# One core, a two-layer perceiver: the stretch ahead of the first attention in another order, and three smaller edits

## The chip, the cores and the metric

One core of one Trainium2 chip runs the whole program in one launch. The metric is device microseconds (us), median of several runs; lower is better. Engines: PE (TensorE matmul, PEld its weight loads), DVE (VectorE), ACT (ScalarE), POOL (GpSimd), SP (SyncE, which here only issues DMAs).

## The reference, cut to what matters

Eight sequences of 64 tokens of 128 numbers (512 rows) pass six layers, each added to the residual `x`:

```
L0 xattn: q = (LN(LN(x))*gamma + beta) Wq, k, v = context Wkv (16 heads of 64), masked softmax, Wo
L0 attn : linear attention (relu q, k)        L0 ffn: quantized gate / up / down
L1 xattn: cross-attention, no mask            L1 attn: Laplacian attention
L1 ffn  : router, 8 experts of width 512 (at most 160 rows each) and a shared one
```

The context is 8 x 1601 keys of 96 numbers; one mask row set of 64 x 1601 serves L0 xattn. With these inputs the first 1152 keys (9 chunks of 128) are masked for all rows and the mask is the same in every row, which the kernel finds out at run time.

## The kernel before, in words

**Tiling.** Cross-attention folds the key weights into the queries (`Ah` = Wq Wk^T by head) and the value weights into the output (`Bp` = Wv Wo), so keys and values are the context itself, once transposed (`ctxTh` + `ctxTl`, float16 high and low part, keys as columns) and once as it lies (`ctxNh`, `ctxNl`). Scores are computed chunk by chunk (128 keys x 1024 query rows), three matmuls for high and low parts; ACT takes the exponential and its float16 high part, DVE the low part, PE multiplies with the context. A step is one chunk of one sequence.

**Two versions of the first attention.** `att0` goes over all 13 chunks of a sequence (104 steps), `att0s` over the last 4 (32 steps, "tail"). A flag made from the mask decides. `either` (L674 to L681) has each of the five engines wait for the flag, load it into a register (L677) and branch: `att0` stands in the If body, `att0s` in the Else body behind it. These inputs take `att0s`.

**Before the first attention.** SP issues all loads on one queue: x, the constants `cf`, Wq, Wk, Wv, Wo, small vectors, mask, then the context tails of the 8 sequences (two DMAs each) with `ch` (float16 constants) after the first, then rows of constants for `ctxTh` and `Qh`, then the mask row (`maskb`, L934) which waits for DVE. PE (from L1411) transposes Wq and Wk (L771), multiplies them by head (L788), transposes the 8 context tails (L1424), makes a bias row (`gp`, L1430), transposes the vectors (L1432) and Wv (L771), checks that mask rows do not differ (L1439), transposes the flag column (L1442) and the normalized rows (L725), and only then reaches the branch. DVE does two layer norms (`dve_ln`, L704 to L714, each waiting for a power on POOL, L720), copies the products, takes the flag from the mask (L1132 to L1154).

**Queries** (`pe_queries`, L822 on). For each of 16 heads PE computes the query (L838, two records a head), ACT copies the high part (L862), DVE takes the low part (L875). After every odd head from the third on, PE computes scores of a block of rows for the largest score (L418) and DVE reduces them (L431). In `att0s` PE also makes the four Wv Wo products (L792) after heads 6, 8, 10 and 12, which ACT copies (L820). Then DVE rounds the maxima (L559), PE transposes them (L331), DVE writes them into `Qh` (L538), and the scores begin (L348 to L350). SP waits for the last product (`abs` at 8), then branches and loads the head keys (L666) that POOL splits while the attention runs.

**After the first attention** PE multiplies with `Bp` (L403), ACT copies (L743), PE transposes back (L738) and transposes weights of the next layer (L725); 15 matmuls on constants (`pe_busy`, L764) follow while DVE and POOL do the next layer norm.

**Experts.** Chunk k of 36: PE multiplies (L1607 to L1609), ACT takes relu (L1115), DVE splits into float16 high and low (L1369, L1371), PE multiplies out two chunks later (L1619 to L1621). Every fourth chunk DVE picks the chosen rows (L1381) and POOL adds them to the total (L1017).

Of the kernel before, what the change touches and what calls it, by code (L numbers as in the profile page):

```python
# [27 lines left out]
P = 128  # L28
# [48 lines left out]
H_ID, H_ONES, H_TRI, H_DIFF, H_NEG, H_IND, H_ROW = np.cumsum([0, 128, 128, 128, S, CD, 512]).tolist()  # L77
# [46 lines left out]
def perceiver(nc, a, out):  # L124
    ctx = ExitStack()
    with ctx:
# [107 lines left out]
        BVO = [6, 8, 10, 12]  # L234
# [198 lines left out]
        def pe_attention(pe, t):  # L433
            if t is att0:
                pe_absorb(pe, "w0", 1, (bank(2), bank(3)))
                pe.wait_ge(sem("abs"), 8)
                pe_heads(pe, t)
            pe_queries(pe, t)
            pe.wait_ge(sem("ql"), HEADS + (HEADS // 2 if t is att1 else 0))
# [22 lines left out]
            pe_heads_out(t, ready[1]).then_inc(sem("heads_p"), 1)  # L462

# [32 lines left out]
        def act_attention(act, t):  # L496
            if t is att0:
                act_products(act, "w0", range(4, 8), (bank(2), bank(3)))
# [74 lines left out]
        def dve_attention(dve, t):  # L573
            if t is att0:
                dve_heads(dve, t)
            dve_queries(dve, t)
            dve_round(dve, t, 0)
# [122 lines left out]
        def dve_ln(dve, tag, src, ready):  # L700
# [10 lines left out]
            nc.vector.tensor_scalar(ve[:, :], mv[:, :, 1], LN_EPS, None, ALU.add).then_inc(sem("ln_var"), 1)  # L711
            dve.wait_ge(sem("ln_rstd"), nth(tag))
# [48 lines left out]
        def pe_busy(o, n):  # L761

            for _ in range(n):
                nc.tensor.matmul(o, ident16, ch[:, 0:HALF], start=True, stop=True)  # L764
# [51 lines left out]
        def dve_absorb(dve):  # L816
            copy_absorb(dve, range(4), lambda o, i, f: nc.vector.tensor_scalar(o, i, f, None, ALU.mult), "w0", [bank(k) for k in range(4, 8)])
# [4 lines left out]
        def pe_queries(pe, t):  # L822
# [7 lines left out]
            for h in range(HEADS):  # L830
                if h >= 4:
# [12 lines left out]
                if t is att0s and h in BVO:  # L844

                    pe_absorb(pe, "w0", 1, MISC, [BVO.index(h)])
# [7 lines left out]
        def act_queries(act, t):  # L854
# [5 lines left out]
            for h in range(HEADS):  # L860
                act.wait_ge(sem("q"), 16 * t.layer + h + 1)
                nc.scalar.activation(q_view(Qh, h), bank(h % 4)[0:CD, :].rearrange("p (b s) -> p b s", b=B), ACT.Copy)\  # L862
                    .then_inc(sem("qh"), 1)
                if t is att1 and h % 2 == 0 and h:
                    low(h - 1)
                if t is att0s and h in BVO:
                    act_products(act, "w0", [4 + BVO.index(h)], MISC)
# [3 lines left out]
        def dve_queries(dve, t):  # L871
            for h in range(HEADS):
                if t is not att1 or h % 2 == 0:
                    dve.wait_ge(sem("qh"), 16 * t.layer + h + 1)
                    nc.vector.tensor_tensor(q_view(Ql, h), bank(h % 4)[0:CD, :].rearrange("p (b s) -> p b s", b=B),  # L875
                                            q_view(Qh, h), ALU.subtract).then_inc(sem("ql"), 1)
                if h % 2 and h > 1:
# [4 lines left out]
        def load_absorb(eng, tag, wq, wk, wv, wo):  # L882

            eng.dma_start(Wq, wq).then_inc(sem(tag + "_wqk"), 16)
            eng.dma_start(Wk[0:CD, :], wk).then_inc(sem(tag + "_wqk"), 16)
            eng.dma_start(Wv[0:CD, :], wv).then_inc(sem(tag + "_wvo"), 16)
# [25 lines left out]
        def _(sp):  # L912
            sp.dma_start(xs[:, :, :], a["x"].rearrange("b s d -> (b s) d").rearrange("(t p) d -> p t d", p=P))\
                .then_inc(sem("x_in"), 16)
            sp.dma_start(cf[:, :], a["cf"]).then_inc(sem("cf"), 16)
            load_absorb(sp, "w0", a["L0_xattn_Wq"], a["L0_xattn_Wkv"][:, 0:1024], a["L0_xattn_Wkv"][:, 1024:2048],
                        a["L0_xattn_Wo"])
# [790 lines left out]
```

## Time and profile before

| what | value |
|---|---|
| three runs | 699.39, 702.76, 704.51 us (median 702.76) |
| the profiled execution | 698.2 us, span 696.4 us, so 1.8 us lie outside the span |
| busy share | PE 90%, DVE 75%, ACT 59%, POOL 12% |
| mean granted TensorE clock | 0.972 |
| HBM read | 16.02 MB, 23 GB/s over the span |

A busy PE is not PE at its peak; what a stage costs is read from the chain of waits and from the stage's own window. The granted clock has two levels, 1.00 (2.4 GHz) and 0.50 (1.2 GHz).

### The profile page before, as it was taken

How to read it: one execution, taken by the hardware profiler on the slowest of the kernel's cores; microseconds unless marked ns; L12 is line 12 of the kernel's file. 1: busy time of each engine (PE TensorE's matmuls, PEld its weight loads, DVE VectorE, ACT ScalarE, POOL GpSimd, SP SyncE). 2: the span in 40 equal slices, each digit the busy share in tenths (PEclk: the TensorE clock that was granted, in tenths of full speed). 3: DMA queues.
4: the chain of work that ended last, by engine and by line, in shares of the span. 5: the costliest groups of instructions: out<-in, count | busy, mean ns of one | idle time of the engine just before them, and what ended most of it. 6: DMA issues, size and time to landing. Idle time of an engine off the chain costs nothing.

```text
span 696.4 us, 13722 instructions
## 1 busy us (share of the span) xinstructions
PE 624.2 (90%) x5681; PEld 389.2 (56%) x5681; DVE 525.5 (75%) x836; ACT 411.3 (59%) x515; POOL 81.3 (12%) x87
## 2 busy tenths in 40 slices
PE   3496999999989779899999999999999999889996
PEld 3342566666657444366666666666666666544332
DVE  5465888786445767799898989989898855267997
ACT  2342867788313425566777777777777787613553
POOL 3703920000010000000000000000000000920121
PEclk9698999999999999999999999999999999999999
DMA  9304300000130000000000000000000001700000
GB/s 248 49 0 102 99 5 2 1 2 2 50 107 0 1 0 1 0 2 1 2 1 2 2 1 2 1 2 1 2 1 3 1 2 43 232 0 2 0 1 16
DMA packets 25687, 17.21 MB, mean 25 GB/s; under 512 B 14084, under 2 KB 23556, under 8 KB 25604
## 3 DMA queue, kind: packets, MB, share of 16 engines
q1 hardware_dynamic: 25621, 16.30, 9.0%
q8 instruction: 46, 0.75, 0.5%
q14 instruction: 20, 0.16, 0.1%
HBM read 16.02 MB, written 0.26 MB: 23 GB/s over the span
## 4 chain that ended last, share of the span: by engine, by line
PE 60%; DVE 24%; issue 5%; ACT 5%; SPq 3%; DMA 2%; POOL 0%; DVEq 0%; ACTq 0%
PE PS L348 7%; PE PS L349 7%; PE PS L350 7%; PE PS L323 6%; DVE Pl L525 6%; PE PS L363 5%; PE PS L367 5%; PE PS L365 5%; PE PS L838 4%; DVE mx L533 3%; PE PS L403 2%; DVE Ql L1371 2%; DVE pool L569 2%; DVE Qh L538 1%; DVE mx L431 1%
## 5 line engine op out<-in xcount | busy, mean ns | idle before, releaser
L525 DVE TENSOR_TENSOR Pl<-pool,Ph 128x1024 f16<-128x1024 f32 (+1 forms) x136 | 167.0, 1228 | 31.7 <-ACT Ph L480 31.0
L533 DVE TENSOR_REDUCE mx<-PS 128x1 f32<-128x401 f32 (+1 forms) x272 | 152.6, 580 | 36.4 <-PE PS L323 34.8
L471 ACT ACTIVATE pool<-PS 128x1024 f32<-128x1024 f32 (+1 forms) x136 | 139.0, 1022 | 60.3 <-PE PS L350 57.4
L480 ACT ACTIVATE Ph<-pool 128x1024 f16<-128x1024 f32 (+1 forms) x136 | 143.7, 1056 | 45.5 <-PE PS L367 43.8
L363 PE MATMUL PS<-ctxNh,Ph 128*128 128x97 f16 (+1 forms) x1088 | 158.5, 206 | 11.9 <-DVE pool L569 8.8
L367 PE MATMUL PS<-ctxNh,Pl 128*128 128x97 f16 (+1 forms) x1088 | 158.2, 207 | 0.0
L365 PE MATMUL PS<-ctxNl,Ph 128*128 128x96 f16 (+1 forms) x1088 | 157.7, 205 | 0.0
L363 PEld LDWEIGHTS PS<-ctxNh,Ph 128*128 128x128 f16 (+1 forms) x1088 | 106.0, 97 | 33.7 <-issue 13.9
L365 PEld LDWEIGHTS PS<-ctxNl,Ph 128*128 128x128 f16 (+1 forms) x1088 | 105.8, 97 | 13.7 <-issue 0.2
L348 PE MATMUL PS<-Qh,ctxTh 104*128 104x512 f16 (+3 forms) x272 | 105.0, 386 | 1.5 <-DVE Qh L538 1.3
L367 PEld LDWEIGHTS PS<-ctxNh,Pl 128*128 128x128 f16 (+1 forms) x1088 | 105.7, 97 | 0.0
L349 PE MATMUL PS<-Ql,ctxTh 96*128 96x512 f16 (+1 forms) x272 | 104.5, 384 | 0.0
L350 PE MATMUL PS<-Qh,ctxTl 96*128 96x512 f16 (+1 forms) x272 | 103.8, 382 | 0.0
L323 PE MATMUL PS<-ctxTh,Qh 96*128 96x401 f16 (+1 forms) x272 | 92.2, 339 | 5.1 <-DVE Qh L538 2.5
L323 PEld LDWEIGHTS PS<-ctxTh,Qh 96*128 96x128 f16 (+1 forms) x272 | 26.2, 96 | 36.4 <-DVE mx L533 10.4
L350 PEld LDWEIGHTS PS<-Qh,ctxTl 96*128 96x128 f16 (+1 forms) x272 | 27.4, 101 | 33.1 <-issue 1.5
L838 PE MATMUL PS<-rows,pool 128*96 128x512 f32 x64 | 33.5, 623 | 6.1 <-issue 5.4
L1006 POOL MEMSET Ql<- 128x512 f32 x1 | 0.5, 524 | 328.1 <-ACT pool L471 328.1
L1115 ACT ACTIVATE Ql<-PS,vcol 128x512 f32<-128x512 f32 x36 | 24.7, 687 | 22.3 <-PE PS L1609 16.1
L764 PE MATMUL PS<-ch 128*128 128x512 f16 x150 | 37.7, 402 | 0.0
L348 PEld LDWEIGHTS PS<-Qh,ctxTh 104*128 104x128 f16 (+3 forms) x272 | 27.2, 100 | 17.1 <-DVE Qh L538 2.2
L349 PEld LDWEIGHTS PS<-Ql,ctxTh 96*128 96x128 f16 (+1 forms) x272 | 27.6, 101 | 11.0 <-issue 1.3
(256 smaller groups left out, 810.3 us busy)
## 6 DMA issues: line engine op xcount, KB each, us to landing
pool<-in_ctx_dram SPq DMA_DIRECT2D x8, 432.0 KB, 3.8
ctxTh<-in_L_ffn_w_dram SPq DMA_DIRECT2D x12, 256.0 KB, 5.5
pool<-in_ctx_dram SPq DMA_DIRECT2D x8, 144.0 KB
pool<-in_L_xattn_Wq_dram SPq DMA_DIRECT2D x2, 512.0 KB, 4.4
pool<-in_L_xattn_Wo_dram SPq DMA_DIRECT2D x2, 512.0 KB, 8.0
ctxTl<-in_L_ffn_w_dram SPq DMA_DIRECT2D x4, 256.0 KB, 6.2
pool<-in_L_xattn_Wkv_dram SPq DMA_DIRECT2D x2, 384.0 KB, 7.2
ch<-in_ch_dram SPq DMA_DIRECT2D x1, 552.0 KB, 7.5
```

The source lines that it names most:

```text
L323: ins = nc.tensor.matmul(o[:, 0:n], Qh[0:t.mrows, b * ROWS + j * P:b * ROWS + (j + 1) * P], ctxTh[0:t.mrows, b * KPAD + k0:b * KPAD + k0 + n],
L348: nc.tensor.matmul(o, ctxTh[0:t.krows, at], Qh[0:t.krows, q], start=True, stop=False)
L349: nc.tensor.matmul(o, ctxTh[0:CD, at], Ql[0:CD, q], start=False, stop=False)
L350: ins = nc.tensor.matmul(o, ctxTl[0:CD, at], Qh[0:CD, q], start=False, stop=t.mask != "full")
L363: nc.tensor.matmul(o, Ph[0:n, q], ctxNh[0:n, at:at + CD + 1], start=(i == 0 and j % 4 == 0), stop=False, skip_group_check=True)
L365: nc.tensor.matmul(o[:, 0:CD], Ph[0:n, q], ctxNl[0:n, at:at + CD], start=False, stop=False, skip_group_check=True)
L367: ins = nc.tensor.matmul(o, Pl[0:n, q], ctxNh[0:n, at:at + CD + 1], start=False, stop=(i == t.n - 1), skip_group_check=True)
L471: nc.scalar.activation(P32[0:n, at], PS[0:n, at], ACT.Exp).then_inc(t.sem("exp"), 1)
L480: nc.scalar.activation(Ph[0:n, at], P32[0:n, at], ACT.Copy).then_inc(t.sem("p_high"), 1)
L525: nc.vector.tensor_tensor(Pl[0:n, at], P32[0:n, at], Ph[0:n, at], ALU.subtract).then_inc(t.sem("p_low"), 1)
L533: nc.vector.tensor_reduce(mx[:, b % 2, k:k + 1], o[:, 0:t.slices[k % t.ns][1]], X, ALU.max)\
L838: nc.tensor.matmul(bank(h % 4)[0:CD, :], Ah[:, h, :], yT[:, :], start=True, stop=True)\
```

## The change

1. **Loads.** SP issues x, the 128 identity columns of `cf`, Wq, Wk, the tails of sequences 0 and 1, Wv, Wo, the constant rows, the other tails, then the rest of `ch` and `cf`. Mask, 64 columns of `ch`, and the vectors are issued by ACT. The bias row's trip through DRAM comes after the head loads.
2. **Constant matmuls first.** DVE fills part of `Ph` with ones, PE runs 24 matmuls of 512 columns on it before it waits for the weights.
3. **Flag.** DVE's mask operations stand in the two waits of the layer norms; PE's check, the vectors, the rows and the flag's transpose stand among the Wq Wk products; POOL's memsets come before its powers.
4. **Among the queries.** Context tails, Wv transposes, Wv Wo products and the bias row are 15 "extras", one after each of the heads 0 to 14, on two banks in turn (`att0` does them before its queries).
5. **Branch.** `att0s` is now the If body, `att0` the Else body behind it; PE's output transposes and the weight transposes after the attention stand inside the body; the 15 matmuls on constants after them are gone.
6. **Before the first scores** `att0s` gets the 6 and 5 matmuls on constants that the second cross-attention already has.
7. **Experts.** The seven additions to the total move from POOL to DVE, behind the split of every fourth chunk.

```diff
         def pe_attention(pe, t):
+            if t is not att1:
+                pe.wait_ge(sem("yT0"), 1)
             if t is att0:
-                pe_absorb(pe, "w0", 1, (bank(2), bank(3)))
-                pe.wait_ge(sem("abs"), 8)
+                ...
             pe_queries(pe, t)
+            if t is not att1:
+                pe.wait_ge(sem("ch"), 16)
+                pe.wait_ge(sem("ctx_tl"), B)
+                pe.wait_ge(sem("gp"), 1)
             pe.wait_ge(sem("ql"), HEADS + (HEADS // 2 if t is att1 else 0))
             if t is att1:
                 pe.wait_ge(sem("ql_act"), HEADS // 2)
+            if t is not att0:
                 pe_busy(bank(0), 6)
             pe_misc(pe, t, ("shift", 0, 0))
-            if t is att1:
+            if t is not att0:
                 pe_busy(bank(0), 5)
+        def pe_first(pe, t):
+            pe_attention(pe, t)
+            pe.wait_ge(sem("small"), 16 * 4)
+            pe_rows_out(pe, "a0", 1)
+            pe.wait_ge(sem("mid"), 16 * 5)
+            pe_rows_T(pe, sraw, bank(2), sem("sT"))
 ... either
-            with eng.If(v > 0):
+            with eng.If(v < 1):
+                run(eng, att0s)
+            with eng.Else():
                 run(eng, att0)
-            with eng.Else():
-                run(eng, att0s)
+        EXTRAS = [("ctx", 0), ("ctx", 1), ("wt", 0), ("wt", 1), ("wvo", 0), ("ctx", 2), ("wvo", 1), ("ctx", 3),
+                  ("wvo", 2), ("ctx", 4), ("wvo", 3), ("ctx", 5), ("ctx", 6), ("ctx", 7), ("gp", 0)]
+        def pe_extra(pe, i):
+            what, b = EXTRAS[i]
+            o = MISC[i % 2]
+            if i >= 2:
+                pe.wait_ge(*extra_read(i - 2))
+            else:
+                pe.wait_ge(sem("abs"), 3 + i)
+            if what == "ctx":
+                pe.wait_ge(sem(f"tail{b // 2}"), 64)
+                ... (four transposes, then ACT's ctxTh and DVE's ctxTl)
+            elif what == "wt":
+                pe.wait_ge(sem("w0_wvo"), 32)
+                pe_weights_T(pe, "w0", [MISC.index(o) + 6], first=4 + b)
+            elif what == "wvo":
+                pe_absorb(pe, "w0", 1, [o] * 4, [b])
+            else: ... (bias row)
 ... pe_queries
+                if t is not att1 and h in (0, 8):
+                    pe.wait_ge(sem("abs"), 2 + h // 4)
                 nc.tensor.matmul(bank(h % 4)[0:CD, :], Ah[:, h, :], yT[:, :], start=True, stop=True)\
                     .then_inc(sem("q"), 1)
+                if t is att0s and h < len(EXTRAS):
+                    pe_extra(pe, h)
+                if t is not att1 and h == 3:
+                    pe.wait_ge(sem("ones_rows"), 48)
+                    pe.wait_ge(sem("ctx_th"), 2)
 ... DVE
+            nc.vector.memset(Ph[:, 0:HALF + P], 1.0).then_inc(sem("warm"), 1)
+            dve_ln(dve, "l0a", xs, (sem("x_in"), 16), mask_row)
+            dve_ln(dve, "l0b", yn, (sem("ln_rows"), nth("l0a")), mask_head)
             ... (flag_d, flag_c)
+            dve_absorb(dve, range(2))
             ... (flag_r, flag_i)
+            dve_absorb(dve, range(2, 4))
 ... DVE, experts
                 split_hidden(k)
+                if k % HC == 3 and k > 2 * HC:
+                    add_chosen(k // HC - 1)
 ... PE
-            pe.wait_ge(sem("cf"), 16)
+            pe.wait_ge(sem("warm"), 1)
+            for _ in range(24):
+                nc.tensor.matmul(bank(3), Ph[:, HALF:HALF + P], Ph[:, 0:HALF], start=True, stop=True)
+            pe.wait_ge(sem("ident"), 16)
             pe.wait_ge(sem("w0_wqk"), 32)
             pe_weights_T(pe, "w0", range(4))
+            ... (mask check), pe_absorb(pe, "w0", 0, AB, range(2)), vectors, rows, flag column
+            pe_absorb(pe, "w0", 0, AB, range(2, 4))
+            either(pe, pe_first)
-            ... (context tails, gp, vectors, Wv, mask check, flag, rows; either; rows out, weights of L0 attn)
-            pe_busy(bank(7), 15)
```

## Rows read from the trace of the kernel before

**Rows 1.** Busy us by stretch: start:end, length, each engine (instructions), granted clock, DMA.
```profile
0.00:9.17 9.17, 0.00 (x0) 0.03 (x1) 3.96 (x22) 1.28 (x1) 1.47 (x10) 1.00 0.79 229
9.17:16.20 7.03, 5.93 (x48) 5.47 (x48) 5.00 (x9) 2.17 (x4) 3.68 (x5) 1.00 1.18 273
16.20:28.28 12.08, 8.21 (x49) 5.53 (x49) 8.31 (x17) 5.25 (x11) 11.49 (x27) 0.78 0.55 88
28.28:33.69 5.41, 0.00 (x2) 0.00 (x1) 0.00 (x0) 0.78 (x1) 2.15 (x6) 0.50 0.05 12
33.69:63.03 29.34, 25.76 (x96) 12.30 (x96) 18.46 (x24) 11.44 (x20) 1.90 (x2) 0.95 0.13 31
63.03:68.39 5.36, 3.11 (x8) 1.10 (x9) 2.94 (x3) 0.00 (x1) 3.35 (x3) 0.58 0.47 108
```

**Rows 2.** Chain that ended last, 25 to 72 us: start, us, what.
```profile
28.28 5.41 issue
33.69 5.12 PE PS L838 x8
...
52.86 0.38 PE PS L418 x2
53.24 0.86 PE PS L838 x2
54.10 1.53 PE PS L792 x12
...
66.16 0.43 PE PS L349
```

**Rows 3.** Timeline, 0 to 64 us: start, us, engine, line, operation [idle before, releaser].
```profile
6.41 1.12 DVE L714 TENSOR_SCALAR rows<-xs,mv,rstd 128x128 f32<-128x128 f32 x4 [1.21 <-POOL rstd L720]
...
9.17 3.22 PE L771 MATMUL PS<-cf,pool 128*128 128x128 f32 x16 [9.17 <-DMA pool<-in_L_xattn_Wkv_dram]
...
10.18 2.94 DVE L714 TENSOR_SCALAR rows<-rows,mv,rstd 128x128 f32<-128x128 f32 x4 [1.13 <-POOL rstd L720]
...
12.97 2.71 PE L788 MATMUL PS<-pool 64*128 64x96 f32 x32 [0.58 <-ACT pool L801]
...
16.19 1.33 DVE L1132 TENSOR_REDUCE flag_c<-Pl 64x1 f32<-64x1152 uint8 x1
...
16.21 0.98 PE L1424 MATMUL PS<-cf,pool 128*96 128x128 f32 x8 [0.53 <-DMA pool<-in_ctx_dram]
...
17.45 1.03 DVE L1133 TENSOR_SCALAR maskb<-Pl 64x1601 f16<-64x1601 uint8 x1
...
28.32 0.78 ACT L1036 ACTIVATE rows<-PS,vcol 128x512 f32<-128x512 f32 x1 [2.23 <-PE PS L725]
...
58.94 1.27 DVE L875 TENSOR_TENSOR Ql<-PS,Qh 96x512 f16<-96x512 f32 x2
```

**Rows 4.** Timeline of PE in the second layer: the same 16 weight transposes.
```profile
212.53 1.70 PE L771 MATMUL PS<-cf,pool 128*128 128x128 f32 x16
```

**Rows 5.** Timeline around SP's own branch, after the last Wv Wo product.
```profile
55.67 0.49 ACT L820 ACTIVATE Bp<-PS 128x384 f32<-128x384 f32 x1 [0.94 <-PE PS L792]
...
57.20 16.59 SPq L666 DMA_DIRECT2D pool<-in_ctx_dram  x5
```

**Rows 6.** Timeline behind the first attention, ACT and PE.
```profile
192.08 0.69 ACT L743 ACTIVATE rows<-PS,vcol 128x512 f32<-128x512 f32 x1 [3.10 <-PE PS L403]
...
193.81 3.40 PE L764 MATMUL PS<-ch 128*128 128x512 f16 x15
...
198.35 0.66 PE L725 MATMUL PS<-cf,rows 128*128 128x128 f32 x4 [1.14 <-DVE rows L714]
```

**Rows 7.** Busy us by stretch in the experts (columns of rows 1).
```profile
642.26:647.86 5.60, 5.60 (x26) 2.33 (x26) 5.18 (x10) 3.34 (x6) 0.00 (x0) 1.00 0.00 0
647.86:684.48 36.62, 34.67 (x152) 13.65 (x151) 34.87 (x55) 20.08 (x31) 8.25 (x6) 1.00 0.00 0
```

**Rows 8.** Single lines in the experts: line, engine, operation, count, ns min/median/max.
```profile
L1017 POOL TENSOR_TENSOR Qh<-Qh x7: 1373/1375/1377, 649.9 to 686.5; 128x512 f32<-128x512 f32 x7
...
L1371 DVE TENSOR_TENSOR Ql<-Ql x36: 691/693/1639, 636.4 to 688.8; 128x512 f16<-128x512 f32 x36
```

More of the change, by code:

```diff
@@ L497, in act_attention @@
             if t is att0:
-                act_products(act, "w0", range(4, 8), (bank(2), bank(3)))
+                for i in range(len(EXTRAS)):
+                    act_extra(act, i)
             act_queries(act, t)
@@ L574, in dve_attention @@
             if t is att0:
+                for i in range(len(EXTRAS)):
+                    dve_extra(dve, i)
                 dve_heads(dve, t)
             dve_queries(dve, t)
+            if t is not att1:
+                dve.wait_ge(sem("cf"), 16)
             dve_round(dve, t, 0)
@@ L763, in pe_busy @@
             for _ in range(n):
-                nc.tensor.matmul(o, ident16, ch[:, 0:HALF], start=True, stop=True)
+                nc.tensor.matmul(o, ident16, ch[:, H_ID:H_ID + HALF], start=True, stop=True)
+        def pe_extra(pe, i):
[7 more added lines that the diff above has]
+                pe.wait_ge(sem(f"tail{b // 2}"), 64)
+                for c in range(TAILS):
+                    _, n = chunk(TAIL0 + c)
+                    ins = nc.tensor.transpose(o[0:CD, c * P:c * P + n], tail_raw[0:n, b, c, :], ident[0:n, 0:n])
+                ins.then_inc(sem("ctx_tp"), 1)
+            elif what == "wt":
[3 more added lines that the diff above has]
+                pe_absorb(pe, "w0", 1, [o] * 4, [b])
+            else:
+                pe.wait_ge(sem("cf"), 16)
+                pe.wait_ge(sem("vecs"), 2 * 16)
+                nc.tensor.matmul(o[0:1, 0:2 * S], emb[:, :], cf[0:BUCKETS, C_ONEHOT:C_ONEHOT + 2 * S],
+                                 start=True, stop=True).then_inc(sem("gp_p"), 1)
@@ new lines, in extra_read, with act_extra @@
+        def extra_read(i):
+            what, b = EXTRAS[i]
+            if what == "ctx":
+                return sem("ctx_tl"), b + 1
+            if what == "wt":
+                return sem("wTs"), 5 + b
+            if what == "wvo":
+                return sem("abs"), 5 + b
+            return sem("gp"), 1
+        def act_extra(act, i):
+            what, b = EXTRAS[i]
+            o = MISC[i % 2]
+            if what == "ctx":
+                at = slice(b * KPAD + TAIL0 * P, b * KPAD + KEYS)
+                act.wait_ge(sem("ctx_tp"), b + 1)
+                nc.scalar.activation(ctxTh[0:CD, at], o[0:CD, 0:KEYS - TAIL0 * P], ACT.Copy).then_inc(sem("ctx_th"), 1)
+            elif what == "wt":
+                act_absorb(act, "w0", {4 + b: 6 + i % 2}, [4 + b])
+            elif what == "wvo":
+                act_products(act, "w0", [4 + b], [o] * 4)
@@ new lines, in dve_extra @@
+        def dve_extra(dve, i):
+            what, b = EXTRAS[i]
+            o = MISC[i % 2]
+            if what == "ctx":
+                at = slice(b * KPAD + TAIL0 * P, b * KPAD + KEYS)
+                dve.wait_ge(sem("ctx_th"), b + 1)
+                nc.vector.tensor_tensor(ctxTl[0:CD, at], o[0:CD, 0:KEYS - TAIL0 * P], ctxTh[0:CD, at],
+                                        ALU.subtract).then_inc(sem("ctx_tl"), 1)
+            elif what == "gp":
+                dve.wait_ge(sem("gp_p"), 1)
+                nc.vector.tensor_scalar(gp[:, :], o[0:1, 0:2 * S], D ** 0.5 * ERF_A, -MU * ERF_A,
+                                        ALU.mult, ALU.add).then_inc(sem("gp"), 1)
```

154 lines of the change are left out of this document (62 added, 92 removed).

## The prediction

> **What bounds the kernel now.** I read the stretches first, then the chain of waits, then the timeline around each wait. PE is busy 90% of the span, but the change touches places where it is not, or where it works at the slow clock. Ahead of the first attention the stretches show four things [rows 1]: 9.17 us in which PE does nothing because the weights have not landed; 19.11 us of prologue (7.03 + 12.08) in which PE works 14.1; 5.41 us in which no engine but POOL and one ACT operation works at all; and 29.34 us of queries. The chain puts the 5.41 us down to "issue" [rows 2]: PE had transposed the rows, ACT's `yT` was written at 28.32 + 0.78 = 29.10 [rows 3], and still the first query starts at 33.69. What lies there in PE's program is the flag's load and the branch over the whole body of `att0`. SP passes a flag's load and a branch over a short body too: its last condition is met at 55.67 + 0.49 = 56.16 and its DMA starts at 57.20 [rows 5], so 1.04 us. The difference, 5.41 against 1.04, I take for the price of a far target.
>
> The clock is the second cost. The 16 weight transposes take 3.22 us at 9.17 and 1.70 in the second layer [rows 3, 4]: the first are slow although the printed level is 1.00 there, so the printed level is no guide before PE has worked. The granted clock falls to 0.50 around the branch and again around the first scores [rows 1], where a 512-column matmul takes 0.43 us [rows 2]; in the block of constant matmuls it takes 3.40 / 15 = 0.23 [rows 6].
>
> The third is in the experts. One expert's period without a POOL addition is 5.60 us, the next six take 36.62, 6.10 each [rows 7]; there DVE's subtraction goes from 0.69 to 1.64 us when POOL's 1.375 us addition runs beside it [rows 8].
>
> **The change, part by part.** The sum is made against the profiled execution, 698.2 us.
>
> *Start of the queries.* The weights land at 9.17 [rows 3]. 656 of 784 constant columns (336 KB) leave the queue ahead of them, 1.5 us at the 229 GB/s of that stretch [rows 1]; mask and vectors (135 KB) now come beside them, 0.6 us back: 8.3. The 24 constant matmuls start at about 1.5 (an estimate: after one fill); the first 3.2 us slow like the transposes, so 8 x 0.43 + 16 x 0.23 = 7.1, until 8.6; all slow they would last until 11.8. Then 16 transposes at 1.70, and ACT's copies (paced at some 0.6 each, four of them) end at 11.4. Half of the Wq Wk products, 2.71 / 2 = 1.36 [rows 3]: 12.8. The vectors and rows (0.2 and 0.66, [rows 6]) until 13.6, if the layer norms are done. They ended at 13.12 [rows 3]; that last step took 2.94 us, the same step before it 1.12, and during the slow one POOL ran its memsets. The memsets move ahead of the powers, but the context split of POOL follows the second power at once; I take the middle, 12.4. The mask's two operations, 1.33 and 1.03 us, stand in the waits for POOL, 1.21 and 1.13 long [rows 3], so DVE loses 0.1, if the mask has landed by 5; that its DMA heads a queue of its own speaks for it. Flag check and flag column 0.2, the other half of the products 1.36: PE is free at 15.2. With a branch like SP's the first query starts at 16.3 instead of 33.69: **-17.4**. Ends: 15.5, and 20.6 with 5.41 for the branch.
>
> The fall-through is what no row shows. The Trainium skill (Runtime: NRT & Kernel Launch, "Instruction fetch mechanics") says that prefetch is sequential and that a taken branch out of the window stalls for a DMA; by that rule the start is spared and the end of the body, a jump over `att0`, stalls in its place, which is the second rival's time; the trace has no jump there to compare.
>
> Nothing else that moved out is late: tails, Wv and Wo are the same bytes, PE had used all of them by 28.28 in the old order [rows 2], and the extras with the last tails come after 35. What is new is PE's wait for the constant rows at head 3, at about 21 us. The mask row is issued behind all of the tails and the rest of the constants; 2.1 + 1.9 + 1.1 MB were moved by 28.28 [rows 1], some 20 us at 250 GB/s, so it lands between 20 and 24: **+0.5** (0 to 3).
>
> *Queries.* PE's work was 16 heads at 0.86, eight maxima at 0.38, four products at 1.53 [rows 2] = 22.9 in 29.34 us. Of the other 6.4, 1.7 are the slow start (four heads 5.12 instead of 3.44), 4.7 waits, most of them DVE's last reductions. The extras add eight contexts at 0.98 / 2 = 0.49 (the row is two sequences), two Wv transposes at 0.42 [rows 3, 4], the bias row at 0.3: 27.9. DVE had 18.46 busy and gets eight subtractions of some 0.6, ACT 11.44 and ten copies of 0.49 [rows 1, 5]: both stay below 32.6, and each extra's bank is read two heads before it is needed. So 27.9 + 4.7 = 32.6 instead of 29.34: **+3.3**.
>
> *First scores.* Six matmuls stand on the chain before the first exponential, 2.56 us slow, 1.3 at full rate: **-1.3**, if the 11 constant matmuls hold the clock; if not, 0. They lie in waits for DVE.
>
> *Behind the attention.* ACT was idle for 3.10 us before L743 [rows 6]; a jump at 5.41 would make it 2.3 late, at 1.04 nothing, and below nothing there is no gain, since the matmul ended that wait. **+0.6**. PE's rows start at 198.35; without the 15 matmuls PE rests 4.4 us before, a rest like that before the first scores, after which the clock was 0.58 on average [rows 1]. The price of such a start is what the first transposes paid, 3.22 - 1.70 = **+1.5** (0 to 3.3).
>
> *Experts.* Six periods go from 6.10 towards 5.60. DVE then has its addition, 0.69, on top of 5.18 busy in 5.60 [rows 7, 8]: 5.87 if nothing overlapped; but where DVE's operations queue they overlap a little, two subtractions of 0.69 take 1.27 [rows 3, 8], which over ten operations gives some 5.4, below PE's 5.60. I take 5.65: 2.7, and 0.4 for the last: **-3.1** (-1.9 to -3.9). POOL has nothing left there to disturb.
>
> The moved bias trip on SP, waited for in the last layers, and the order of columns in `ch` cost nothing: hundreds of us lie between.
>
> Sum: -17.4 + 0.5 + 3.3 - 1.3 + 0.6 + 1.5 - 3.1 = **-15.9**. From 698.2 that is 682.3; the profiled execution was 4.6 below the median of the runs shown, 702.76, and below the fastest of them, so for a median I take 702.8 - 15.9 = **687**. Own range: the ends above give 680 to 693.
>
> **The rivals.**
> - *The start is not spared* (the If body is not what PE has at hand, or the 5.41 us is the load itself): the gain shrinks by 5.41 - 1.04 = 4.4, **691**. For it: no row shows the fall-through. Against: SP's 1.04 contains load and branch. This is also the case in which the swap doesn't do what it says. 12%.
> - *The end pays*: every engine stalls for a far target behind the body, ACT is 2.3 late and PE's slow start costs the full 3.3: 1.7 + 1.8 more, **690.5**. It is what the skill's rule on taken branches asks for. Against: DVE and SP have slack there, and an engine may reach the jump before its last results are in. 12%.
> - *Experts bound by DVE* at 6.1: +3.1, **690**. For it 5.87 by plain addition is already above PE. 5%.
> - *Late mask row*: PE stands at head 3 for 3 us more, and everything is behind it: **690**. 5%.
> - *Slower*: PE runs the queries at the slow clock. With 15 extras, each waiting for a bank read by ACT or DVE, PE's work could come in pieces like those at 63 to 68 us (3.11 of 5.36 busy, clock 0.58 [rows 1]); 27.9 us of work at half rate cost 27.9 more, **715**. It decides from 16 of the 27.9 us on. Against: the same loop with fewer insertions ran at 0.95 [rows 1], and the new one has a larger share of PE work. 6%.
>
> **How the numbers follow.** The forecast has 60%, its time is 687. The range reaches over the first four rivals and the spread of the runs: **679 to 697**; the slow case and some of its neighbours are left out. A measurement here tells 1%, 7.0 us, so faster means below 695.7: all of the forecast but 2 points and most of the four rivals, 0.88; within 1% what is left of them, 0.07; slower 0.05.
>
> **What would show it.** Right: the 24 matmuls end near 8.6 and the weight transposes take 1.7; the first query at 15.5 to 17.5 with an idle of about 1 us before it; 33 us from there to the last reduction; six scores in 1.3 us at clock 1.00; expert periods of 5.6 to 5.7 with no subtraction above 0.75. Wrong: an idle of 4 us or more before the first query; clock 0.50 inside the queries; ACT's L743 operation later against the last product than 0.2 us; a wait of PE for a DMA at head 3. The forecast falls if the queries take over 40 us or start after 21.

## The result, and the profile after

The changed kernel takes 694.12 us (median of 4 runs, 692.33 to 695.61) against 702.49 us of the kernel before in runs beside it (699.39 to 704.51): ratio 0.9884, 95% interval 0.984 to 0.9928, 8.4 us less where 15.9 were forecast. The profiled execution of before was a quick one (698.2), so between the two profiled spans, 696.4 and 692.8, only 3.6 us lie. Five places in the two timelines split them:

| start or end of | before | after | forecast for the stretch | measured |
|---|---|---|---|---|
| first query starts | 33.69 | 16.30 | -17.4 | -17.4 |
| last reduction of the queries ends | 63.03 | 59.85 | +0.5 + 3.3 | +14.2 |
| first exponential starts | 68.39 | 64.05 | -1.3 | -1.2 |
| attention's last division starts | 179.98 | 176.28 | | +0.6 |
| first expert's row starts | 642.26 | 643.21 | +0.6 + 1.5 | +4.7 |
| span ends | 696.4 | 692.8 | -3.1 | -4.6 |

The lines that the middle of the table is read from, first of the kernel before, then of the kernel after (DVE's last reduction of the maxima, ACT's first exponential, DVE's last division of the attention):

```profile
61.93 1.10 DVE L431 TENSOR_REDUCE mx<-PS 128x2 f32<-128x898 f32 x1 [0.72 <-PE PS L418]
...
68.39 1.02 ACT L471 ACTIVATE pool<-PS 128x1024 f32<-128x1024 f32 x1 [8.99 <-PE PS L350]
...
179.98 0.21 DVE L564 RECIPROCAL rinv<-PS 128x8 f32<-128x8 f32 x1 [1.38 <-PE PS L367]
```
```profile
58.75 1.10 DVE L433 TENSOR_REDUCE mx<-PS 128x2 f32<-128x898 f32 x1 [1.09 <-PE PS L420]
...
64.05 1.02 ACT L489 ACTIVATE pool<-PS 128x1024 f32<-128x1024 f32 x1 [8.42 <-PE PS L352]
...
176.28 0.21 DVE L583 RECIPROCAL rinv<-PS 128x8 f32<-128x8 f32 x1 [1.38 <-PE PS L369]
```

The start came as forecast to a tenth. The timeline of the kernel after (start, us, engine, line, operation, idle before and what ended it; SPq is the issuing of SP's transfers), which answers to [rows 2, 3]:

```profile
1.60 7.50 PE L1508 MATMUL PS<-Ph 128*128 128x512 f16 x24 [1.60 <-DVE Ph L1213]
...
9.76 1.73 PE L859 MATMUL PS<-cf,pool 128*128 128x128 f32 x16 [0.66 <-DMA pool<-in_L_xattn_Wkv_dram]
...
13.96 5.66 SPq L1020 DMA_DIRECT2D pool<-in_ctx_dram  x1
...
14.55 1.61 PE L876 MATMUL PS<-pool 64*128 64x96 f32 x16
...
16.30 1.07 PE L928 MATMUL PS<-rows,pool 128*96 128x512 f32 x2
...
24.62 0.79 SPq L1029 DMA_DIRECT2D ctxTh<-maskb  x1
...
28.86 0.93 PE L420 MATMUL PS<-ctxTh,Qh 105*128 105x449 f16 x2 [7.43 <-DMA ctxTh<-maskb]
...
29.59 1.92 PE L928 MATMUL PS<-rows,pool 128*96 128x512 f32 x2
```

The 24 constant matmuls end at 9.10, the weights' transposes run at the fast rate, and next to no branch shows ahead of the first query (PE's work before it ends at 16.16). Then PE stands: the maxima of the first pair of heads wait 7.43 us for the mask row, which SP issued only at 24.62, because it was itself held (5.66 us in one issue). Behind that stand a pair of query matmuls takes 1.92 us instead of 1.07. The stretches of the kernel after (columns of rows 1) show both:

```profile
14.00:17.00 3.00, 2.86 (x23) 2.20 (x24) 2.09 (x7) 1.00 (x2) 1.05 (x3) 1.00 1.25 80
17.00:20.00 3.00, 3.00 (x16) 1.67 (x15) 1.92 (x4) 2.11 (x5) 0.00 (x0) 1.00 1.03 60
...
28.86:36.00 7.14, 7.13 (x18) 3.93 (x19) 1.78 (x2) 1.09 (x2) 4.60 (x12) 0.50 0.00 1
```

From 14 to 20 us the queue moves 60 to 80 GB/s with its engines fully busy, where [rows 1] had 273 on average from 9.17 to 16.20; after the stand PE is busy without a gap, at clock 0.50. In the experts the rows that answer to [rows 7, 8] are better than forecast, a period of 5.60 us for each expert:

```profile
643.21 0.38 PE L1697 MATMUL PS<-Ph,ch 9*128 9x512 f16 x1
...
648.82 0.38 PE L1697 MATMUL PS<-Ph,ch 9*128 9x512 f16 x1
...
654.42 0.38 PE L1697 MATMUL PS<-Ph,ch 9*128 9x512 f16 x1
```

### The profile page after: what moved, and what is told of

The parts are those of the page before. It is cut to its first block, busy times and chain, and to the rows that moved or that the text cites. A ratio compares the mean times of both kernels' runs of the same rounds, so it can differ in the third digit from the quotient of the medians.

```text
span 692.8 us, 13777 instructions
## 1 busy us (share of the span) xinstructions
PE 632.3 (91%) x5701; PEld 393.7 (57%) x5701; DVE 522.3 (75%) x844; ACT 410.7 (59%) x515; POOL 69.7 (10%) x80
## 4 chain that ended last, share of the span: by engine, by line
PE 58%; DVE 17%; issue 6%; ACT 3%; POOL 3%; DMA 1%; SPq 0%; POOLq 0%; DVEq 0%; ACTq 0%
PE PS L350 7%; PE PS L351 6%; PE PS L352 6%; PE PS L325 6%; DVE Pl L544 5%; PE PS L365 5%; PE PS L369 5%; PE PS L367 5%; DVE mx L552 3%; POOL ctxNl L781 2%; PE PS L928 2%; DVE pool L588 2%; PE PS L405 2%; PE PS L1676 1%; PE PS L1688 1%
## 5 line engine op out<-in xcount | busy, mean ns | idle before, releaser
L544 DVE TENSOR_TENSOR Pl<-pool,Ph 128x1024 f16<-128x1024 f32 (+1 forms) x136 | 168.7, 1240 | 30.9 <-ACT Ph L498 30.2
L928 PE MATMUL PS<-rows,pool 128*96 128x512 f32 x64 | 36.5, 660 | 0.8 <-ACT rows L1177 0.7
L350 PEld LDWEIGHTS PS<-Qh,ctxTh 104*128 104x128 f16 (+3 forms) x272 | 27.0, 99 | 15.9 <-DVE Qh L557 1.3
L954 ACT ACTIVATE Qh<-PS 96x512 f16<-96x512 f32 x32 | 19.0, 594 | 28.5 <-PE PS L928 28.5
```

Of the source, the lines that this page charges most:

```text
L350: nc.tensor.matmul(o, ctxTh[0:t.krows, at], Qh[0:t.krows, q], start=True, stop=False)
L544: nc.vector.tensor_tensor(Pl[0:n, at], P32[0:n, at], Ph[0:n, at], ALU.subtract).then_inc(t.sem("p_low"), 1)
```

## The experiments

**Theory T:** the lost gain is the stand for the mask row, and the clock that falls behind it. **Rivals:** the bytes would stop PE in any order; the queries are long of themselves; the clock falls for another reason. Each kernel was timed beside runs of before; medians of different sets differ by up to 2 us for before itself (700.6 to 702.5), so ratios are given, and stages from the profile where less than that counts. A stand is time in which PE waits and does nothing; fillers are matmuls on constants whose results nobody reads; the rows are the three transfers `ones`, `qrows` and the mask row. Theories and rivals with other letters are stated in the expectation that stands ahead of each result.

### The mask row

*Mask row early.* The mask row's wait and transfer move up, directly behind `ones` and `qrows`:

```diff
+                    sp.wait_ge(sem("maskb"), 1)
+                    sp.dma_start(ctxTh[KS:KM, :]..., maskb[0:1, ...]...)
             sp.dma_start(ch[:, S:H_END], a["ch"][:, S:H_END]).then_inc(sem("ch"), 16)
             sp.dma_start(cf[:, P:C_END], a["cf"][:, P:C_END]).then_inc(sem("cf"), 16)
-            sp.wait_ge(sem("maskb"), 1)
-            sp.dma_start(ctxTh[KS:KM, :]..., maskb[0:1, ...]...)
```

> Only the place of one transfer changes: the mask row goes to SP's queue directly behind ones and qrows instead of behind the last twelve tails, ch and cf. Theory T (the gain was lost because PE stood 7.43 us at head 3 for a row that was queued last, and the clock fell to 0.50 behind that stand): PE's wait at head 3 falls from 7.43 to under 2 us, the granted clock stays at 1.00 through heads 4 to 15, the queries take 32 to 34 us instead of 43.55, and the kernel takes 682 to 685 us. Rival A (bytes: the queue is full until 28 us, so the next late transfer, ones and qrows themselves or the tails of sequences 2 and 3 at 23.5 us, stops PE in the same stretch): a wait of 2 to 4 us stays at head 3 or head 5, the clock falls all the same, and the kernel takes 689 to 692 us. Rival B (the queries are long of themselves, since fifteen extra pieces cost more than was counted): the wait goes but the queries still take 39 us or more, 690 us.

Measured: 682.89 us, ratio 0.9729 (0.9681 to 0.9777), as theory T has it; 11.2 us less than the changed kernel. The timeline:

```profile
16.89 1.07 PE L928 MATMUL PS<-rows,pool 128*96 128x512 f32 x2
...
23.07 0.55 PE L420 MATMUL PS<-ctxTh,Qh 105*128 105x449 f16 x2 [1.03 <-DMA ctxTh<-maskb]
23.46 1.02 PE L928 MATMUL PS<-rows,pool 128*96 128x512 f32 x2
...
48.86 1.09 DVE L433 TENSOR_REDUCE mx<-PS 128x2 f32<-128x898 f32 x1 [0.72 <-PE PS L420]
```

Its last reduction ends at 49.95: the queries take 33.1 us, the clock shows 1.00 to the end of them. Rivals A and B fall.

*Warm wait.* The transfers stay late; PE fills the stand:

```diff
                 if t is not att1 and h == 3:
+                    for _ in range(34 if t is att0s else 0):
+                        nc.tensor.matmul(bank(4), Ph[:, HALF:HALF + P], Ph[:, 0:HALF], start=True, stop=True)
                     pe.wait_ge(sem("ones_rows"), 48)
```

> The transfers stay as in the changed kernel; PE runs 34 constant matmuls (7.2 us at 0.21 us each) between head 3's query and its wait for the rows, so that the stand is filled with work but stays as long. It separates the two halves of the loss. Theory T (the wait itself costs 7.4 us, and the fall of the clock behind it another 3 to 4): the first maxima still start at 28.9 us, the clock stays at 1.00 after them, and the kernel takes 690 to 691 us, 3 to 4 us less than the changed kernel. Rival D (the clock falls for another reason, such as the mix of matmuls in the queries): the clock shows 0.50 behind head 3 as before and the time stays at 694 us. Rival E (the clock is all of it, the wait is caught up later): 686 us or less.

Measured: 688.16 us, ratio 0.9802 (0.9759 to 0.9845):

```profile
22.12 7.50 PE L934 MATMUL PS<-Ph 128*128 128x512 f16 x34
29.47 0.55 PE L420 MATMUL PS<-ctxTh,Qh 105*128 105x449 f16 x2
29.85 1.02 PE L928 MATMUL PS<-rows,pool 128*96 128x512 f32 x2
...
55.55 1.09 DVE L433 TENSOR_REDUCE mx<-PS 128x2 f32<-128x898 f32 x1 [1.03 <-PE PS L420]
```

The maxima come 0.6 us later than in the changed kernel, yet what follows them runs at the fast rate: rival D falls, the clock fell because PE stood. The last reduction ends at 56.64, 3.2 us earlier than the 59.85 of the changed kernel, and another 6.7 earlier with the mask row early. So 9.9 us of the stage are 6.7 for the stand and 3.2 for the clock. Rival E falls too, since the stand is not caught up. The total moved by 6.0, more than the 3.2, and came out between theory T's time and rival E's; the other 2.8 lie behind the queries, where the code is the same.

*Rows behind the tails.* All three rows behind the last tail, ahead of `ch` and `cf`:

```diff
                 if b == 1:
                     load_products(sp, "w0", a["L0_xattn_Wkv"][:, 1024:2048], a["L0_xattn_Wo"])
-                    sp.dma_start(ctxTh[CD:KS, :], a["ones"])...
-                    sp.dma_start(Qh[CD:KM, :], a["qrows"])...
+            sp.dma_start(ctxTh[CD:KS, :], a["ones"])...
+            sp.dma_start(Qh[CD:KM, :], a["qrows"])...
+            sp.wait_ge(sem("maskb"), 1)
+            sp.dma_start(ctxTh[KS:KM, :]..., maskb[0:1, ...]...)
             sp.dma_start(ch[:, S:H_END], a["ch"][:, S:H_END]).then_inc(sem("ch"), 16)
```

> All three rows (ones, qrows, mask row, in this order) behind the last tail and ahead of ch and cf, as before the change; no other edit. To be compared with the mask row early (682.9 us, all three rows ahead of the tails of sequences 2 to 7; PE waits 1.03 us at head 3 until 23.07). Theory Q (the rows for a few partitions move at 60 to 80 GB/s and take some 6 us of all sixteen engines wherever they stand, the tails move at 200 us or more per second in GB, so the last of the rows lands about when everything up to it has been moved): tails 2 to 7 land by 18 us instead of 26, the three rows by 23.5 to 25, PE waits 2 to 3 us at head 3, and the time is 684 us if the clock holds over that wait, 687 if it falls. Rival (the rows are slow only because they were mixed with tails in the queue): they land by 20 us, no wait at head 3, 682 us. Rival (it is ch and cf, 864 KB, that made the mask row late, not the tails): the wait is as with the mask row early, 683 us.

Measured: 689.23 us, ratio 0.9835 (0.9806 to 0.9863). PE's timeline and two stretches:

```profile
26.08 0.93 PE L420 MATMUL PS<-ctxTh,Qh 105*128 105x449 f16 x2 [4.22 <-DMA ctxTh<-maskb]
26.80 1.91 PE L928 MATMUL PS<-rows,pool 128*96 128x512 f32 x2
```
```profile
14.00:17.00 3.00, 2.83 (x27) 2.36 (x25) 2.26 (x6) 0.99 (x2) 1.86 (x6) 1.00 1.10 231
...
20.00:23.00 3.00, 1.86 (x11) 0.94 (x9) 2.32 (x4) 2.07 (x5) 2.84 (x8) 1.00 1.00 92
```

Theory Q, with a wait longer than it gave (4.22 us) and a time 2 us above its upper one: tails move at 231 GB/s (14 to 17 us), the rows at 92 (20 to 23), issued by 17.9 and landed at 26.08. It is not only the place of the mask row: `ones` and `qrows`, 344 KB into eight and nine partitions, are slow in each of the places tried, and what stands behind them on the queue is late. The Trainium skill (DMA: Bandwidth & Descriptors, "Why a DMA increments its semaphore by 16 and not by 1") says that a transfer from SP's queue runs on the largest number of engines, up to 16, that divides the slowest dimension of both its sides. By that, as an estimate, `ones` would run on eight engines and `qrows` on nine, and half of 231 GB/s would be 116. The trace agrees in direction only: it has 92, and the view that averages over the 16 engines shows them busy (1.00). So what the rows hold the queue with stays open; that it is the small number of partitions, no run separates from other traits of these transfers.

*Rows on ACT's queue.* The three transfers are issued by ACT behind its own four (`sp.dma_start` becomes `act.dma_start`, behind `emb`).

> All three rows (ones, qrows, mask row) are issued by ACT, on its own queue, behind its four small transfers; SP's queue then holds tails, weights, ch and cf alone. Theory T: as with the mask row early, no wait of PE at head 3 above 2 us and 682 to 685 us; what is gained beside that is that the tails of sequences 2 and 3 come earlier than 23.5 us. Rival C (a transfer into few partitions takes the sixteen engines whichever queue it is on: 56 to 82 GB/s were moved between 15 and 21 us): the rows now run beside the query weights, which land 2 us or more later than the 9.7 us of the changed kernel, the first query comes at 18 us or later instead of 16.30, and the kernel is slower than the one with the mask row early by about that, 685 to 687 us.

Measured: 691.81 us (684.37 to 694.89), ratio 0.9794 (0.9716 to 0.9872):

```profile
14.71 3.22 PE L859 MATMUL PS<-cf,pool 128*128 128x128 f32 x16 [6.08 <-DMA pool<-in_L_xattn_Wkv_dram]
...
25.40 2.02 PE L928 MATMUL PS<-rows,pool 128*96 128x512 f32 x2
...
32.13 0.55 PE L420 MATMUL PS<-ctxTh,Qh 105*128 105x449 f16 x2
```

Rival C, and worse than it said: the rows run beside the query weights, which land 5.0 us later (14.71 against 9.76); the constant matmuls have ended by then, the transposes take 3.22 again, and from there to the first query it is 10.7 us instead of 6.5.

### The branch, and the jump behind the body

*Branch order.* Mask row early, and the bodies as they were:

```diff
-            with eng.If(v < 1):
-                run(eng, att0s)
+            with eng.If(v > 0):
+                run(eng, att0)
             with eng.Else():
-                run(eng, att0)
+                run(eng, att0s)
```

> The mask row early, and the branch as it was: the general body behind If, the body that runs (att0s) behind Else. To be compared with the kernel with the mask row early alone (682.9 us; flag at 15.60, first query at 16.89 with PE working until 16.76). Theory T (the order of the two bodies is worth something, since the body behind Else is a jump far ahead): an idle time of PE of about 1 us, as SP's 1.04 before, shows between the weights' last product and the first query, which comes at 17.9 us, and ACT and DVE start late by as much; 683.5 to 684.5 us. Rival: the order is worth nothing, the first query comes at 16.9 us and the time is 683 us.

Measured: 692.22 us, ratio 0.9859 (0.9819 to 0.99): 9.3 us more than with the mask row early alone, not 1.

```profile
24.62 1.99 PE L928 MATMUL PS<-rows,pool 128*96 128x512 f32 x2 [8.15 <-issue]
...
26.66 0.59 ACT L954 ACTIVATE Qh<-PS 96x512 f16<-96x512 f32 x1 [10.96 <-PE PS L928]
```

PE stands 8.15 us with nothing but "issue" to show, with the flag ready at 15.45 (15.31 + 0.14). In the kernel before the jump to the Else body took 5.41 [rows 2], with the DMA engines at 0.05 of their time [rows 1]; here they are at 0.82 over the stand. So the swap of the two bodies is worth 9.3 us in the new prologue; what it would be worth by itself in the old one was not run, the stand there was 5.41. Part of the 9.3 is the clock, which is 0.50 behind the stand (a pair of query matmuls takes 1.99 us). This kernel has no jump at the end of the body that runs, since nothing stands behind it to be jumped over; that serves as a control below.

*Fillers behind the attention.* `pe_busy(bank(7), 15)` returns, at the end of `pe_first`.

> The mask row early, and the 15 filler matmuls behind the first attention put back (at the end of the body, behind the transposes of the second layer's weights), where PE now stands 4.97 us and the clock shows 0.50 after it. To be compared with the mask row early alone (682.9 us). Theory T (taking them out lets the clock fall for the rows' transposes and the linear layer's matmuls): the transposes of the rows take 0.66 us instead of 1.11, the clock is 1.00 from 184 to 192 us, and what follows comes 2 to 3 us earlier; 680 to 681 us. The forecast's own term was 1.5 us: 681.4 us. Rival (the clock falls again a little later, so that the gain is given back within the next stages, as the slow stretches at 196 to 200 us suggest): 682 to 683 us.

Measured: 682.58 us, ratio 0.9724 (0.9697 to 0.9751), the rival's number, for a reason that none had. DVE's rows, then PE:

```profile
182.96 1.38 DVE L740 TENSOR_SCALAR rows<-xs,mv,rstd 128x128 f32<-128x128 f32 x4 [1.13 <-POOL rstd L746]
186.42 0.66 PE L751 MATMUL PS<-cf,rows 128*128 128x128 f32 x4 [3.16 <-issue]
```

The transposes of the normalized rows are fast (0.66), but start 2.08 us after DVE has written those rows (184.34), once more with "issue" ahead of them: the jump over `att0`, which the wait for the rows had covered, now comes 3.4 us later and shows. From the attention's last division to the second layer's `yT1` (ACT's copy of the transposed rows) it is 21.1 us, against 20.1 without the fillers.

*Fillers, late weights.* SP holds the second layer's weights back until those rows are written:

```diff
             sp.wait_ge(sem("heads_p"), 1)
+            sp.wait_ge(sem("ln_rows"), nth("l1"))
             load_absorb(sp, "w1", a["L1_xattn_Wq"], a["L1_xattn_Wk"])
```

> As the kernel with the mask row early and the 15 fillers behind the attention, and SP now holds the second layer's four weight transfers back until the normalised rows are written (5 us later), so that the sixteen DMA engines are free while the engines jump out of the body. In the kernel without this, PE stood 3.16 us at the jump with nothing but issue to show, until 186.42 us, though the rows were there at 184.34. Theory J (the jump out of the body waits for its code, and the code waits behind the weights' bytes on the saturated engines): the stand falls to the rows' own end, the rows' transposes follow the rows within 0.2 us, so that this place gains 1.5 to 2 us over the kernel with fillers alone; the total shows it if the clock behind it does not take it back: 680 to 681 us against 682.6. Rival (the jump costs 3 us of itself): the stand stays at 3 us and the time at 682 to 683 us. Rival (the weights come too late now): PE waits for them at their transposes near 200 us, and the time is 684 us or more.

Measured: 680.50 us, ratio 0.9701 (0.9672 to 0.973):

```profile
183.13 1.38 DVE L740 TENSOR_SCALAR rows<-xs,mv,rstd 128x128 f32<-128x128 f32 x4 [1.12 <-POOL rstd L746]
...
184.57 0.65 PE L751 MATMUL PS<-cf,rows 128*128 128x128 f32 x4 [1.13 <-DVE rows L740]
```

Theory J: the stand is gone, PE starts 0.06 us behind the rows. The kernel with the branch order as it was, which has the transfers at their early place but no jump, agrees: there PE starts at 194.65, 0.06 us behind the rows (193.21 + 1.38). So here the stand shows only with both, the jump and the transfers beside it. The 8.15 against 5.41 point the same way, but lie in two kernels that differ in more. That the jump waits for its code is the Trainium skill's reading (Runtime: NRT & Kernel Launch, "Instruction fetch mechanics": a taken branch out of the window stalls for a DMA), which these places agree with. The page of each profile does list DMA queues for instructions (68 packets, 0.94 MB in the changed kernel), but not which packet a stand waited for.

*Late weights alone*, without the fillers:

> As the kernel with the mask row early (no fillers behind the attention), with the second layer's weight transfers held back until the normalised rows are written. There PE's transposes of the rows started 0.65 us behind the rows' end (186.72 against 186.07 us). Theory J (that is what the jump out of the body costs beyond the wait that covers it, because its code waits behind the weights' bytes): the gap falls to 0.1 us, and the total is 682 to 683 us, hardly to be told from 682.9. Rival (the weights come too late): a wait for them at the transposes near 202 us, 684 us or more.

Measured: 683.31 us (680.64 to 689.5), ratio 0.9726 (0.9701 to 0.9752). In its profile PE starts at 190.56, 0.05 us behind the rows (189.12 + 1.39), where the changed kernel had 0.64 (195.24 against 193.22 + 1.38). With the mask row early alone it is 0.65 (186.72 against 184.69 + 1.38). So 0.6 us is what the jump cost the changed kernel; no total can show it. The profiled execution was the slowest of the seven (689.5); its first query came 4 us late, as the last section tells.

### The clock, the fillers, the additions

*No constant matmuls.* Mask row early, the loop of 24 taken out.

> The mask row early, without the 24 constant matmuls in the first wait. To be compared with the mask row early alone (682.9 us). Theory T (they keep the clock at 1.00 for the chain from the weights to the first queries): the weights' transposes take 3.2 us instead of 1.73, the chain from their start to the first query about 10.7 us instead of 6.5 (the times at either clock in the kernels with the rows on ACT's queue and with the mask row early), the first query comes at 20 to 21 us and the kernel takes 686 to 687 us. Rival (the transfers hide it: PE has to wait for the mask row until 23.07 us anyway, so a later start of the queries costs only what goes beyond): the first maxima come at 24 to 25 us instead of 23.07 and the time is 684 to 685 us.

Measured: 687.02 us, ratio 0.9786 (0.9747 to 0.9825). The transposes take 3.22, the first query comes at 18.19 (not 20: the second half of the Wq Wk products takes 1.61 us again, where it took 2.93 with the rows on ACT's queue), the maxima at 23.41, 0.3 later than with the matmuls, since PE waits for the mask row there. That is the rival's mechanism with theory T's time. Most of the difference came after, at slower stretches: 2.0 us more from the last reduction to the first exponential, where the fillers themselves ran at the half rate (see the next experiment), 4.1 more from the attention's last division to the first expert (468.2 against 464.0). What the 24 matmuls are worth is not settled by it, beyond the 1.3 us at the first query.

*No fillers before the scores.* `t is not att0` becomes `t is att1` at both places.

> The mask row early, without the six and five filler matmuls that the change put around the first shift of the running body (the second attention keeps its own). To be compared with the mask row early alone (682.9 us; last reduction of the queries ends at 49.95, shift at 50.29, first scores at 51.83, 0.22 us apart). Theory T (they keep the clock up for the first scores): the first scores come up to 0.3 us earlier but at half the rate (0.43 us apart), the first exponential is about 1 us later, 684 us. Rival (they cost their place and save nothing, or the clock does not fall in 3 us): the scores come earlier at the same rate, 682 us.

Measured: 686.82 us, ratio 0.9772 (0.9731 to 0.9813). The scores follow one another by 0.43 us instead of 0.22, at clock 0.52, and from the last reduction to the first exponential it takes 4.87 us (48.91 to 53.78) instead of 3.45: 1.4, as theory T and the forecast's 1.3. But that holds only where the fillers themselves run at the full rate. Their first six, with the mask row early and in the changed kernel:

```profile
48.66 1.46 PE L789 MATMUL PS<-ch 128*128 128x512 f16 x6
```
```profile
58.50 2.50 PE L789 MATMUL PS<-ch 128*128 128x512 f16 x6
```

In nine of the twelve profiles with these fillers the six took 2.5 to 2.8 us, at clock 0.50 for most of that time, and held up the shift behind them: the stretch took 4.2 to 4.5 us in seven of them, and 5.34 and 5.45 in two (*no constant matmuls* and *more fillers*), longer than the 4.87 without any. So what they are worth lies between a gain of 1.4 and a loss of 0.6 us, and what decides it no run shows. The attention's last division came 2.2 us earlier than with the mask row early alone, and the total's 3.9 lie behind it: from that division to the first expert 471.2 us, against 464.0, of which 1.95 are a stand of PE with "issue" ahead of the linear layer's matmuls.

*More fillers* (14 become 24 ahead of the gated stage's last scale; fillers and late weights as above).

> As the kernel with fillers and late weights, with 24 instead of 14 fillers in the gated stage where PE stands 2.62 us for a scale in front of the last 24 matmuls (237.58 us in the kernel with fillers; the clock showed 0.74 to 0.84 from 220 to 260 us there, and 1.00 or nearly in the kernel with the mask row early alone). Theory S (what was gained behind the attention was given back by the clock in this stage): the 24 matmuls take 4.4 us instead of 5.4, the first six of the second attention's queries 2.8 instead of 4.5, and the time falls by 2 to 3 us against the kernel with 15 fillers and late weights. Rival (the fillers run at the half rate themselves and hold up the scale's matmuls): no gain, or 1 to 2 us lost.

Measured: 678.86 us, ratio 0.9685 (0.965 to 0.972), the lowest here, 2.0% below the changed kernel by the ratios. Stretches without and with the ten more:

```profile
230.00:240.00 10.00, 6.07 (x27) 4.35 (x26) 6.91 (x17) 2.87 (x6) 0.00 (x0) 0.75 0.00 0
```
```profile
230.00:240.00 10.00, 8.07 (x47) 4.72 (x46) 7.90 (x22) 3.83 (x7) 0.00 (x0) 1.00 0.00 0
```

The clock rose there, and the 24 matmuls of the gated stage took 2.92 us instead of 5.33, less than theory S gave. But the six queries behind kept their 4.51 us, and from the last division to the first expert it took 462.3 us against 462.8; the totals' ranges overlap (677.8 to 684.0 against 679.3 to 683.9). That ten more fillers gain anything in the whole is not shown.

*Additions on POOL.* The seven additions return to POOL, all else as in the changed kernel (mask row late).

> The seven additions of the experts' outputs go back to POOL, all else as in the changed kernel. If moving them made the experts' period 5.60 us instead of 6.10 and the last one's way to the end 7.4 instead of 8.9, the period is 6.10 again and the kernel takes 698 to 699 us (4.5 us more). If the period came from something else in the change, it stays at 5.60 and the time at 694 us. The forecast's own term (3.1 us) would give 697 us.

Measured: 697.06 us, ratio 0.9923 (0.9894 to 0.9952); 2.9 more than the changed kernel, by intervals that overlap, so the stage decides. The period is 6.10 again, and the slow subtraction is back:

```profile
655.01 1.64 DVE L1461 TENSOR_TENSOR Ql<-Ql 128x512 f16<-128x512 f32 x1
656.58 0.41 DVE L1459 CAST Ql<-Ql 128x512 f16<-128x512 f32 x1
657.02 0.69 DVE L1461 TENSOR_TENSOR Ql<-Ql 128x512 f16<-128x512 f32 x1
```

From the first expert's row to the end of the span: 53.3 us with POOL, 49.6 with DVE, 54.1 in the kernel before. The additions are 3.7 of the 4.6. The other 0.9 is the last store of the result, which takes 2.7 us from its issue to the end of the span both with POOL and with DVE, and 3.6 in the kernel before.

## Why the prediction was right in direction and too large

- **Start of the queries: right, -17.4, to the tenth by luck.** Constant matmuls until 9.10 (8.6 forecast), weights landed at 9.76 (8.3), transposes 1.73 (1.70), PE free at 16.16 (15.2): 1.0 us later than worked out. The branch took 0.14 us where 1.04 was put, and the two errors cancel: first query 16.30 (16.3). The fall-through, which no row had shown, is thereby shown. The other end, "20.6 with 5.41 for the branch", was too mild: with the branch order as it was, the first query came at 24.62.
- **The mask row: the step that failed.** It stood at +0.5 (0 to 3); it cost 9.9 in the stage, 6.7 as a stand and 3.2 as a clock of 0.50 behind it. The working took 250 GB/s for the whole queue, from averages over the stretches of rows 1. Shorter stretches of the kernel before show a slow one, which the averages hide (columns of rows 1):

```profile
14.00:17.00 3.00, 2.47 (x31) 2.29 (x29) 2.87 (x5) 0.16 (x1) 0.70 (x3) 1.00 1.26 258
17.00:20.00 3.00, 2.01 (x18) 1.50 (x16) 3.00 (x5) 2.03 (x5) 2.92 (x5) 1.00 1.09 195
20.00:23.00 3.00, 1.03 (x11) 0.83 (x9) 1.68 (x4) 0.98 (x3) 2.84 (x9) 0.99 0.50 61
```

  From 20 to 23 us, by the order of the queue, the end of the last tails and then `ones` and `qrows` were on it, at 61 GB/s, last, where little waited for them. The change put them ahead of twelve tails and the mask row behind them all. The rival "late mask row" had the mechanism, but only 3 us of it and no clock; the rival "slower" had the clock, for another cause. Neither joined them.
- **Queries: right in size, in part by luck.** 33.1 us with the mask row early, of which 1.0 is the wait that is left, against 32.6 + 0.5 forecast. PE worked 29.8 of them, where 27.9 were counted, and stood for less than was put: 3.3 instead of 4.7 + 0.5. The fifteen extras fit (DVE busy 23.5, ACT 15.7).
- **First scores: right in size, half in mechanism**, -1.2 (-1.3). The six scores went at the full rate, as forecast. But the first six fillers ran mostly at 0.50 and held up the shift, so against the 4.87 without fillers the changed kernel's 4.20 gains 0.7; the other 0.5 came without them.
- **Behind the attention: right in mechanism, partly in place.** ACT's operation came 3.10 us behind the product as before, so the jump cost it nothing (+0.6 forecast); it cost PE 0.6. The slow transposes were there (1.11 us, clock 0.50), and so were the linear layer's first matmuls behind them, before and after:

```profile
199.70 1.12 PE L1463 MATMUL PS<-rows,pool 128*128 128x512 f32 x2 [0.26 <-ACT rows L1045]
```
```profile
195.24 1.11 PE L750 MATMUL PS<-cf,rows 128*128 128x128 f32 x4 [4.96 <-DVE rows L739]
...
197.04 2.07 PE L1532 MATMUL PS<-rows,pool 128*128 128x512 f32 x2
```

  From the last division to the second layer's `yT1` it took 20.11 us instead of 19.07, and to DVE's first operation on the linear layer's products (L1273) 27.10 instead of 24.34: +2.8, where +2.1 was forecast. With fillers and late weights both are back, 19.06 and 24.34; with fillers alone the second is 27.74, with late weights alone 26.86. So these 2.8 us are the jump and the missing fillers. The other 1.9 up to the experts no experiment ties to the change: nearly the same code took 462.3 to 471.2 us from the last division to the first expert in the fourteen profiles, with the slow stretches at other places.
- **Experts: right, better than forecast**, -4.6 (-3.1): the period went all the way to 5.60, not 5.65, which is 3.0 in six periods, and the last expert gave 0.7. The 0.9 of the last store is not the additions' doing, and what it comes from is open.

## What to carry to other kernels

Before a transfer is moved up a queue, look at the rate of its own stretch, not at a mean: here the two that go into eight and nine partitions moved slowly and delayed what stood behind them, and the transfer that PE needs first must not be behind such ones. A wait of PE can cost twice, as the 7.43 us did: once as a stand and again at half the clock behind it; filling it with matmuls got the second part back, but only removing it got the first. A far jump took 5.41 us where nothing covered it, even with the DMA engines idle, so order the bodies for the branch that runs; at the end of a body, let a wait cover the jump, and keep large transfers from being issued just ahead of it.

## What was not expected of the hardware

- The far jump to the Else body took 5.41 us with the DMA engines idle (kernel before) and 8.15 with them busy (branch order as it was); the jump at the end of the If body showed 0.05 to 0.06, 0.4 to 0.7 or 2.1 us, by what covered it and what was being transferred.
- Three small transfers on a second queue (351 KB) delayed the first queue's 1.2 MB by 5 us.
- The start differs between executions: in the profile of *late weights alone* the weights landed at 11.16 us, 2.35 us after the last constant matmul, the transposes took 2.23 us and the first query came at 20.85, 4 us later than the 16.89 with the mask row early alone, whose prologue is the same.
